# Maxima over the partitions by matmuls instead of by GpSimd, in a kernel of cross attention and a soft decision tree

### What is the reference?

```python
def xattn(x, ctx):                       # x [2,2048,512], ctx [2,77,512]
    Q, K, V = x @ W_Q + b_Q, ctx @ W_K + b_K, ctx @ W_V + b_V      # 16 heads of 32
    attn = softmax(Q K^T / sqrt(32))
    return (attn V) @ W_O + b_O
def tree(x):
    gate = sigmoid((x @ Wq.T) @ routers.T)                         # 255 nodes
    lp = leaf_probs(gate)                # [., 256], 8 levels of products
    return (lp @ leaf_values) @ Wout_w.T + Wout_b
x = x + xattn(layernorm(x), ctx)
x = x + tree(layernorm(x))
```

### What was edited?

- The ten reductions on GpSimd go. In their place TensorE multiplies the column of maxima, broadcast along the free axis, with the identity (spread_max). Each partition of a PSUM bank then holds all 128 maxima, and VectorE reduces them along the free axis, for two columns in one instruction (scale_of).
- The spreads stand at fixed places in TensorE's order: after the keys' projection, in the midst of the values' projection, in the first query projection, at tiles 0 and 17, and ahead of the second pair's logits in phase B. Four of the six write bank 6, which the transposes use too, and new waits keep them apart (gates_scaled, scale_set[LV_]).
- In the prologue, ScalarE takes the keys out of PSUM ahead of W_Q's high halves, and VectorE takes the keys' maximum ahead of W_Q's scale, and the keys' scale and low halves ahead of the values.
- The scale of W_O moves from the third group of heads of tile 0 to the fourth; the halves of the gate matrix at tile 17 are made in its last two groups instead of over all four.
- The two identities are loaded right after the context instead of after the first rows of x.

```diff
--- before.py
+++ after.py
...
@@ -152,7 +151,8 @@
         consts_set, pool_consts, ones_set = sem("consts_set"), sem("pool_consts"), sem("ones_set")
         k_mm, v_mm, g_mm, lv_mm = (sem(n) for n in ("k_mm", "v_mm", "g_mm", "lv_mm"))
         kf_done, vf_done = sem("kf_done"), sem("vf_done")
-        absmax_done, allmax_done, scale_step = sem("absmax_done"), sem("allmax_done"), sem("scale_step")
+        absmax_done, allmax_mm, scale_step = sem("absmax_done"), sem("allmax_mm"), sem("scale_step")
...
@@ -256,6 +256,8 @@
         @block.sync
         def _(sp):
             sp.dma_start(cT[:], chunked(ctxT)).then_inc(cT_in, 16)
+            sp.dma_start(ident[:], eye).then_inc(consts_set, 16)
+            sp.dma_start(ident16[:], eye16).then_inc(consts_set, 16)
...
@@ -264,8 +266,6 @@
             sp.dma_start(xs[:, 0:2 * D], x_v[0, :, 0:2 * D]).then_inc(x_first_in, 16)
             sp.dma_start(bv_r, b_V.partition_broadcast(S)).then_inc(bv_in, 16)
             sp.dma_start(oc[:], ones_cols).then_inc(bv_in, 16)
-            sp.dma_start(ident16[:], eye16).then_inc(consts_set, 16)
-            sp.dma_start(ident[:], eye).then_inc(consts_set, 16)
             sp.dma_start(xs[:, 2 * D:XQ * D], x_v[0, :, 2 * D:XQ * D]).then_inc(x_in[0], 16)
             sp.dma_start(wo_f[:], chunked(W_O)).then_inc(wo_in, 16)
             sp.dma_start(bo_r[:], b_O.partition_broadcast(P)).then_inc(bo_in, 16)
@@ -320,6 +320,14 @@
         @block.tensor
         def _(pe):
 
+            def spread_max(at, cols, count):
+
+                pe.wait_ge(absmax_done, count)
+                for n, col in enumerate(cols):
+                    mm = nc.tensor.matmul(bank[:, at, n * P:(n + 1) * P], am[:, col:col + 1].to_broadcast([P, P]), ident[:],
+                                          start=True, stop=True)
+                mm.then_inc(allmax_mm, 1)
+
             pe.wait_ge(cT_in, 16)
             for m in range(KC):
                 pe.wait_ge(wk_in[m], 16)
@@ -328,13 +336,16 @@
                                           wk_f[:, k, m * P:(m + 1) * P], cT[:, k, :], start=(k == 0), stop=(k == KC - 1))
             mm.then_inc(k_mm, 1)
 
+            pe.wait_ge(consts_set, 32)
+            spread_max(6, [WQ_, 6], 2)
             pe.wait_ge(wv_in, 16)
             for b in range(B):
                 for k in range(KC):
                     mm = nc.tensor.matmul(bank[0:S, 2 + b, :], cT[:, k, b * S:(b + 1) * S], wv_f[:, k, :],
                                           start=(k == 0), stop=(k == KC - 1))
+                if b == 0:
+                    spread_max(0, [K_], 3)
             mm.then_inc(v_mm, 1)
-            pe.wait_ge(consts_set, 32)
 
...
@@ -487,10 +498,18 @@
                         if isinstance(i, int) and i == -1:
                             pe.wait_ge(lo_set[WQ_], KC)
                         q_chunks(i + 1, [0, 1])
+                        if isinstance(i, int) and i == -1:
+                            spread_max(2, [V_], 4)
+                        if isinstance(i, int) and i == 0:
+                            spread_max(6, [WO_, 7], 6)
+                        if isinstance(i, int) and i == TPB + 1:
+                            spread_max(6, [G_, 7], 8)
                     if g == 2:
                         if has(i, 1):
                             q_chunks(i + 1, [2])
                         if has(i, -1):
+                            if isinstance(i, int) and i == TPB + 1:
+                                pe.wait_ge(gates_scaled, 1)
                             ctx_T(i - 1, 0)
                         if has(i, 1):
                             q_chunks(i + 1, [3])
@@ -556,7 +575,7 @@
 
             def b_leaf_T(p):
                 if isinstance(p, int) and p == 0:
-                    pe.wait_ge(cxT_ready, NT)
+                    pe.wait_ge(scale_set[LV_], 1)
                 wait(pe, lpl_done, p + 1)
                 wait(pe, lT_ready, p)
...
@@ -586,6 +605,9 @@
                     return
                 if has_b(j, -2):
                     b_leaf_T(j - 2)
+                if isinstance(j, int) and j == 1:
+                    pe.wait_ge(cxT_ready, NT)
+                    spread_max(6, [LV_, 7], 10)
                 if has_b(j, 0):
                     b_logits(j, par)
                 if has_b(j, 1):
...
-            def scale_of(c, *, also=None):
-
-                if also is not None:
-                    step(nc.vector.tensor_tensor(ar[:, c:c + 1], ar[:, c:c + 1], ar[:, also:also + 1], ALU.max))
+            def scale_of(c, at, cols, count):
+
+                dve.wait_ge(allmax_mm, count)
+                step(nc.vector.tensor_reduce(ar[:, c:c + 1], bank[:, at, 0:cols * P], AX_X, ALU.max))
                 step(nc.vector.tensor_scalar(ar[:, c:c + 1], ar[:, c:c + 1], 1e-30, 1.0 / TARGET, ALU.max, ALU.mult))
                 nc.vector.reciprocal(sc[:, c:c + 1], ar[:, c:c + 1]).then_inc(scale_set[c], 1)
                 dve.wait_ge(scale_set[c], 1)
@@ -629,8 +651,9 @@
             absmax(WQ_, wq_f[:].rearrange("p c s -> p (c s)"))
             dve.wait_ge(small_in, 16 * 2)
             absmax(6, bq_c[:])
-            dve.wait_ge(allmax_done, 2)
-            scale_of(WQ_, also=6)
+            dve.wait_ge(kf_done, 1)
+            absmax(K_, kf[:].rearrange("p c s -> p (c s)"))
+            scale_of(WQ_, 6, 2, 1)
             nc.vector.tensor_scalar(bq_c[:], bq_c[:], sc[:, WQ_:WQ_ + 1], None, ALU.mult).then_inc(bq_scaled, 1)
 
             def query_weights_low(ks):
@@ -640,13 +663,8 @@
                     nc.vector.scalar_tensor_tensor(wq_s[:, 1, k, :], wq_f[:, k, :], sc[:, WQ_:WQ_ + 1], wq_s[:, 0, k, :],
                                                    ALU.mult, ALU.subtract).then_inc(lo_set[WQ_], 1)
 
-            def keys_max():
-                dve.wait_ge(kf_done, 1)
-                absmax(K_, kf[:].rearrange("p c s -> p (c s)"))
-
             def keys_scale():
-                dve.wait_ge(allmax_done, 3)
-                scale_of(K_)
+                scale_of(K_, 0, 1, 2)
 
                 nc.vector.scalar_tensor_tensor(dq[:, DQ_EXP:DQ_EXP + 1], ar[:, WQ_:WQ_ + 1], DK ** -0.5,
                                                ar[:, K_:K_ + 1], ALU.mult, ALU.mult)
...
             def values_scale():
-                dve.wait_ge(allmax_done, 4)
-                scale_of(V_)
+                scale_of(V_, 2, 1, 3)
...
             def output_weights_scale():
-                dve.wait_ge(allmax_done, 6)
-                scale_of(WO_, also=7)
+                scale_of(WO_, 6, 2, 4)
...
             def gates_scale():
-                dve.wait_ge(allmax_done, 8)
-                scale_of(G_, also=7)
-                nc.vector.tensor_scalar(dq[:, DQ_TANH:DQ_TANH + 1], ar[:, G_:G_ + 1], 0.5, None, ALU.mult)
+                scale_of(G_, 6, 2, 5)
+                nc.vector.tensor_scalar(dq[:, DQ_TANH:DQ_TANH + 1], ar[:, G_:G_ + 1], 0.5, None, ALU.mult).then_inc(gates_scaled, 1)
...
@@ -792,11 +807,10 @@
                         query_weights_low([3])
                     if isinstance(i, int) and i == -1 and g == 3:
                         values_scale()
-                        keys_low(0)
                     if isinstance(i, int) and i == 0 and g == 1:
                         output_weights_max(WO_, 0)
                         output_weights_max(7, 1)
-                    if isinstance(i, int) and i == 0 and g == 2:
+                    if isinstance(i, int) and i == 0 and g == 3:
                         output_weights_scale()
...
@@ -835,13 +849,11 @@
                         stats(i + 2)
                     if isinstance(i, int) and i == TPB and g in (1, 2):
                         gates_max((G_, 7)[g - 1], g - 1)
-                    if isinstance(i, int) and i == TPB + 1:
-                        if g == 0:
-                            gates_scale()
-                        else:
-                            gates_low(g - 1)
-                            if g == 3:
-                                gates_low(3)
+                    if isinstance(i, int) and i == TPB + 1 and g == 1:
+                        gates_scale()
+                    if isinstance(i, int) and i == TPB + 1 and g == 3:
+                        for k in range(KC):
+                            gates_low(k)
                     if g == 0 and isinstance(i, int) and i == NT - 1:
                         b_normalise(1)
                     if g == 1 and isinstance(i, int) and i in (NT - 2, NT - 1):
...
                 if isinstance(i, int) and i == -2:
-                    keys_max()
+                    keys_scale()
+                    keys_low(0)
                     values()
-                    keys_scale()
                 if isinstance(i, int) and i == 0:
                     keys_low(1)
...
             def leaf_values_split():
-                dve.wait_ge(allmax_done, 10)
-                scale_of(LV_, also=7)
+                scale_of(LV_, 6, 2, 6)
...
             nc.scalar.activation(dq[:, 7:8], mhalf[:, 0:1], ACT.Exp)
```

(35 more changed lines are left out.)

### Where does the old version spend its time?

One profiled execution on the slowest core, in us unless ns is written; L12 is line 12 of the kernel. 1 busy time (PEld: TensorE's weight loads), 2 busy tenths in 40 slices (PEclk: granted clock), 3 DMA queues, 4 the chain that ended last, 5 costly groups with the idle time before them and its releaser, 6 DMA issues.

```text
span 576.0 us, 15789 instructions
## 1 busy us (share of the span) xinstructions
PE 493.3 (86%) x5412; PEld 373.3 (65%) x5412; DVE 434.5 (75%) x1032; ACT 337.9 (59%) x610; POOL 261.7 (45%) x382
## 2 busy tenths in 40 slices
PE   4658179999999999955999999999999559999996
PEld 4157158788788688743768878878855446666662
DVE  1445377988988988953998898898975547888874
ACT  1224155666666666632666666666656649888872
POOL 5114165555555555523555455455543244454420
PEclk9777759999999999996999999999999869999999
DMA  9901950000000000000000000000000001111113
GB/s 278 326 1 19 346 206 2 2 0 0 0 0 0 0 0 0 0 1 1 2 2 0 1 0 0 0 0 0 1 2 1 2 1 73 75 74 73 73 76 144
DMA packets 16102, 25.64 MB, mean 45 GB/s; under 512 B 6268, under 2 KB 9980, under 8 KB 15178
## 3 DMA queue, kind: packets, MB, share of 16 engines
q1 hardware_dynamic: 15786, 25.27, 12.3%
q10 hardware_dynamic: 288, 0.00, 0.0%
HBM read 16.57 MB, written 8.39 MB: 43 GB/s over the span
## 4 chain that ended last, share of the span: by engine, by line
PE 46%; issue 24%; DVE 12%; POOL 7%; ACT 6%; DMA 1%; DVEq 1%; SPq 0%; ACTq 0%; POOLq 0%
PE bank L405 14%; PE bank L430 8%; PE bank L369 6%; PE bank L381 5%; PE bank L356 4%; DVE cT L770 3%; ACT pr L993 3%; POOL xnh L1241 3%; DVE df L742 2%; PE bank L394 2%; PE bank L580 1%; DMA wq_f<-in_W_Q 1%; PE bank L552 1%; PE bank L418 1%; POOL rstd L1232 1%
## 5 line engine op out<-in xcount | busy, mean ns | idle before, releaser
L993 ACT ACTIVATE pr<-df,dq 128x308 f32<-128x308 f32 x128 | 70.8, 553 | 73.9 <-DVE df L742 73.9
L405 PE MATMUL bank<-xT,wq_s 128*128 128x128 f16 x1536 | 105.3, 224 | 2.7 <-ACT xT L987 2.6
L356 PE MATMUL bank<-kd,qT 128*128 128x308 f16 x384 | 73.1, 300 | 30.4 <-POOL qT L1170 30.4
L430 PE MATMUL bank<-wo_s,v_room 128*128 128x512 f16 x384 | 93.8, 380 | 0.9 <-ACT v_room L1010 0.7
L405 PEld LDWEIGHTS bank<-xT,wq_s 128*128 128x128 f16 x1536 | 92.2, 100 | 3.5 <-ACT xT L987 2.3
L999 ACT ACTIVATE pT<-bank 103x384 f16<-103x384 f32 x128 | 62.8, 491 | 34.4 <-PE bank L369 28.0
L1183 POOL TENSOR_TENSOR cxh<-cx,cxh 128x256 f16<-128x256 f32 x64 | 43.4, 678 | 74.7 <-ACT cxh L1005 74.6
L369 PE MATMUL bank<-ident,pr 128*103 128x128 f32 x384 | 66.4, 283 | 11.7 <-ACT pr L993 11.7
L734 DVE TENSOR_REDUCE mx<-bank 128x4 f32<-128x308 f32 x128 | 60.1, 469 | 17.8 <-PE bank L356 17.3
L748 DVE TENSOR_TENSOR pT<-bank,pT 103x384 f16<-103x384 f32 x128 | 69.5, 543 | 4.7 <-ACT pT L999 4.6
L369 PEld LDWEIGHTS bank<-ident,pr 128*103 128x103 f32 x384 | 52.4, 172 | 24.9 <-ACT pr L993 13.0
(11 more groups left out here) (103 smaller groups left out, 816.1 us busy)
## 6 DMA issues: line engine op xcount, KB each, us to landing
out_x<-wk_f SPq DMA_DIRECT2D x15, 512.0 KB, 2.6
xs<-in_x SPq DMA_DIRECT2D x7, 1024.0 KB, 12.3
wk_f<-in_W_K SPq DMA_DIRECT2D x4, 256.0 KB, 4.6
wq_f<-in_W_Q SPq DMA_DIRECT2D x1, 1024.0 KB, 8.1
wv_f<-in_W_V SPq DMA_DIRECT2D x1, 1024.0 KB, 9.9
xs<-in_x SPq DMA_DIRECT2D x2, 512.0 KB, 10.6
wo_f<-in_W_O SPq DMA_DIRECT2D x1, 1024.0 KB, 12.2
fq_f<-in_Wq SPq DMA_DIRECT2D x1, 1024.0 KB, 11.9
```

The lines of the kernel that those rows point to most:

```text
L356: mm = nc.tensor.matmul(s_bank(n2(g)), qT[:, par, a, g, :], kd[:, b, w, g, :], start=(a == w == 0), stop=(w == 1))
L405: mm = nc.tensor.matmul(qw_bank[:, m * P:(m + 1) * P], wq_s[:, w, k, m * P:(m + 1) * P], xT[:, 0, at:at + P], start=(n == k == 0), stop=(n ...
L430: mm = nc.tensor.matmul(qw_bank, cxT[:, at:at + P], wo_s[:, w, k, :], start=(k == a == w == 0), stop=(k == KC - 1 and w == 1))
L993: nc.scalar.activation(pr[:, g % 2, 0:GS], df[:, g % 2, :], ACT.Exp, scale=dq[:, DQ_EXP:DQ_EXP + 1]).then_inc(exp_done, 1)
```

### How fast was the old version?

| | before |
|---|---|
| median of 3 | 577.27 us (575.13 to 578.05) |
| the profiled execution's own time | 577.78 us |
| its span | 576.0 us |
| busy: TensorE / VectorE / ScalarE / GpSimd | 493.3 / 434.5 / 337.9 / 261.7 us |
| the chain that ended last: TensorE, "issue", VectorE, GpSimd | 46%, 24%, 12%, 7% |
| reductions on GpSimd (L1139) | 10 of 399 ns each, 33.3 us idle before them, put down to "issue" |
| granted TensorE clock, 30 to 55, 55 to 70, 70 to 85 and 85 to 100 us | 0.74, 0.79, 0.50, 0.92 |

### Did it help?

New time over old: 0.9313, so faster.

The changed kernel takes 537.21 us (median of 4 executions, 535.97 to 537.52) against 576.63 us before: a ratio of 0.9313 with a 95% interval of 0.9283 to 0.9342, 39.4 us less. The profiled execution took 537.09 us with a span of 535.3 us, 40.7 us less than the span before.

What follows compares the result with a forecast made beforehand. The prediction took GpSimd, with idle gaps around its partition reductions, to bound the kernel where the change acts. Gains of 25 + 2 + 13 + 5 - 1 = 44 us gave 533 us, range 523 to 543.

Steps and rivals of the forecast that it cites:

- The gaps would go with the reductions: GpSimd: idle time with no releaser around each pair of partition reductions, 9.45 and 8.22 us at the first, vanishes with them.
- The way to the other side: Gaps belong to any GpSimd work after a pause, and new waits come on top: about 588 us; chance of slower 0.01.
- Prologue, 25 us: Prologue: first scores at about 32 us instead of 45.73, second tile's at 47 instead of 72.06, 25 us gained.
- Two more us from the clock: TensorE after the prologue: without the wait, its half clock from 70 to 85 us goes, about 2 us gained.
- Tile 16, 13 us: Tile 16: 12.1 us of idling and about 2 us of slow matmuls go, about 1 us is lost again: 13 us.
- Phase B, 5 us: Early phase B: despite the spread's wait for maxima, fourth pair's logits come at about 467.4 instead of 472.3: 5 us gained.
- One us for six spreads and their reductions: On the path across the kernel: the six spreading matmuls and their reductions cost 1 us in all.

### Why was the prediction right?

**The main cause.** Ten reductions in five groups made GpSimd change over to another kind of operation and back, with about 6 us of standing idle on the way there and about 7 us on the way back, more in three of the ten cases (9.45, 8.22 and 12.47 us). TensorE needs GpSimd's low halves for every tile, and so stood behind most of it: ahead of the scores it waited 30.4 us for them before and 1.8 us after. The change takes the reductions away, and the gaps with them: 39.4 us less. At tile 16 it is shown directly: the changed kernel with one pair of reductions put back at tile 16, whose results nobody reads, takes 551.47 instead of 537.21 us, and TensorE again waits 12.11 us there. With these two reductions apart, two ordinary operations between them, the wait is 23.84 us and the kernel takes 561.97 us. For the prologue and phase B no run put a group back; there the cause is read from the same idle times around the same two queue entries (MODIFY_POOL_CONFIG in the trace) in the kernel before, and from their absence after. The Trainium skill says in "GPSIMD Engine Reference", section 2.1 (Instruction dispatch), that the first call to a freshly loaded kernel pays an IRAM load of approximately 6 us "with no visible profile instruction". By that, the trace agrees: 5.56 to 5.87 us ahead of the reductions in these two runs, put down to "issue". That section speaks of a first call; here the time is spent at every change, and the way back, 6.92 to 7.45 us, is not in it.

**The gaps would go with the reductions: right.** The prediction took the idle time around the reductions to be theirs. GpSimd's waits that end with no releaser ("issue") fell from 75 us to 0.3 us. The way to the other side that the prediction named, that any work of GpSimd after a pause would pay for the gap, is refuted: GpSimd still pauses, 12.54 us before its first variance and 8.79 us once in phase B, and what follows waits only for its inputs.

**Prologue, 25 us: right, 25.6 measured.** The first scores were forecast at 32 us and came at 33.12; the second tile's were forecast at 47 and came at 46.47. The fit to 0.6 us is in part luck: the first scores came 1.1 us late, and the first tile then took 13.35 us where 15 were forecast. The new order of the keys and scales has no shown part in the gain: in a kernel with the matmuls and the old order of the prologue these points lie at 32.50 and 46.27 us.

**Two more us from the clock: wrong, 0.3 measured.** The prediction took it that TensorE ran at half clock (granted 0.50, which is 1.2 GHz, from 70 to 85 us) because of the wait for GpSimd alone. In the changed kernel it still runs at half clock from about 50 to 60 us (granted 0.50), behind another wait: it stands for ScalarE's exponentials, and these for VectorE, which first makes the second batch's keys' low halves (4.68 us) in one piece. The kernel before had the same piece at 72.68 us, within its slow stretch. No run moved it, so that it sends the clock down is read from the order of the rows:

```profile
47.98 4.68 DVE L677 SCALAR_TENSOR_TENSOR kd<-kf,sc,kd 32x308 f16<-32x308 f32 x4
```

TensorE's idle time in that stretch, and the query matmuls behind it, 24 in 2.74 us instead of 1.50 at full clock:

```profile
54.43 0.97 PE L380 MATMUL bank<-ident,pr 128*103 128x128 f32 x3 [3.21 <-ACT pr L1003]
...
56.85 2.74 PE L416 MATMUL bank<-xT,wq_s 128*128 128x128 f16 x24 [0.95 <-ACT xT L997]
```

**Tile 16, 13 us: right, 12.9 measured.** Forecast were 12.1 us of waiting and 2 us of slow matmuls, less 1 for the gates' new order and waits at tile 17; 14.13 us were gained at tile 16 and 1.28 us given back at tile 17.

**Phase B, 5 us: mechanism right, term mis-sized; 2.9 us at the fourth pair's logits, 1.9 at the end.** The chain was as forecast: the spread ahead of the second pair's logits waits for the maxima, forecast at 450.3 us of the old time line, which is 411.5 of the new one; the spread started at 411.64. The third pair's logits were then forecast at 460, which is 421.2 of the new line, and came at 422.71; the fourth's at 467.4, which is 428.6, and came at 430.58, 2.0 us late. What the prediction left out is that behind each of the two waits of 4.4 us the matmuls are slow in turn. The second pair's logits took 4.08 us where they had taken 2.78 before, and the chain to the third pair's logits runs through them: VectorE makes that pair's leaves, which need the logits, before it makes the scale. The third pair's took 4.10 us, but they had been slow before too (4.46 us, behind a wait of 2.54), so only the first 1.3 us are new. The granted clock in two stretches of the changed kernel (span, busy time of each engine, clock, DMA share, GB/s):

```profile
402.00:412.00 10.00, 5.58 (x34) 2.98 (x33) 6.67 (x16) 5.57 (x9) 4.53 (x9) 0.99 0.00 0
412.00:428.00 16.00, 11.58 (x95) 9.34 (x95) 7.02 (x19) 8.61 (x14) 3.68 (x6) 0.79 0.00 1
```

That the place of the spread is what costs there is shown: moved behind the logits and transposes, with nothing else changed, it makes the kernel 6.6 us faster by the medians, 530.58 us. The last 1.0 us, lost between the fourth pair and the end, was not followed.

**One us for six spreads and their reductions: not seen apart.** A spread of one column took 0.38 us of TensorE at full clock and one of two columns 0.66 to 0.68; the reductions over PSUM took 0.29 and 0.42 us of VectorE. In the prologue and at tile 16 they are inside the gains above.

In sum, between the two profiled executions: up to the first query group of tile 3, 26 us were forecast (25 and 2, less 1 for the spreads) and 25.9 gained (the 1.7 us that the clock fell short are made up by 0.6 us more in the prologue and by the 1 us charged for the spreads, which the measured gains already hold), tiles 16 and 17 gave 12.9 for 13, and phase B 1.9 for 5: 40.7 us for 44. The missing part is phase B's. By the medians it is 39.4 us, 1.3 us less than between these two executions.

### What carries over to other kernels?

A short idle stretch on GpSimd with no releaser, about 6 us ahead of a reduction over partitions and 7 us behind it, is the price of changing its kind of operation (here between PARTITION_ALL_REDUCE and TENSOR_TENSOR; a COPY fitted between two reductions for nothing), paid per change and not per instruction. When another engine needs GpSimd's ordinary work in every tile, take the reduction from it altogether (a broadcast column times the identity, then a maximum along the free axis), or at least keep the reductions in one group.

When work moves into the fixed order of the busiest engine, the place decides what it costs: put it just ahead of its consumer and behind all that doesn't need it. Here one of six such places cost some 6 us.

### What did the runs show of the hardware?

- The change-over is paid each time, both ways: 5.56 to 6.06 us to the reductions and 6.92 to 7.45 us back at tile 16, over three kernels, with 0.8 us of ordinary work between two groups as with 180 us. The rows of before at tile 16:

```profile
256.99 0.72 POOL L1139 PARTITION_ALL_REDUCE ar<-am  x2 [6.06 <-issue]
264.67 1.29 POOL L1170 TENSOR_TENSOR qT<-cT,qT 128x256 f16<-128x256 f32 x2 [6.96 <-issue]
```

- Of the ten changes of before, the seven that fell where the DMA engines were at most 0.29 busy left 5.81 to 6.06 us idle on the way there and 6.86 to 7.15 us on the way back. The three that fell where they were 0.95 busy or more left 9.45 us (there) and 8.22 and 12.47 us (back). The 9.45 us were not spent on the maxima: VectorE had the second of them at 13.95 us, and the first reduction started at 17.20. That the traffic stretches the change is not tested by a run.
- Four instructions of one form, for the keys' low halves of one batch, took 2.23 us in the kernel before while GpSimd stood still, and 4.68 us in both kernels while GpSimd ran elementwise work on two inputs. The Trainium skill, "GPSIMD Engine Reference", section 1 (Specifications), lists the SBUF interfaces of GpSimd as shared with VectorE, with contention for VectorE instructions with two SBUF inputs. By that, the trace agrees; no run here took GpSimd's work away from beside them.
- In TensorE's timeline, a wait of 12 us and two of 4.4 us were each followed by matmuls at half clock, and so was one of 2.83 us that came 0.7 us behind one of 0.89 us.
